# Earlier small loads and reciprocals, spread transposes and a longer gap fill in an eight-core hybrid block

**Trace summary.** The page is one execution under the profiler, slowest core; times in us unless marked ns, Lnnn a source line. Parts: engine busy times, 40 slices in busy tenths (PEclk is TensorE's granted clock), DMA queues, the critical chain, the costliest instruction groups (busy, mean ns, idle before and its releaser), DMA issues. The chain is left out here.

```text
span 693.6 us, 14321 instructions; the slowest of 8 cores (686.8 to 693.6 us)
## 1 busy us (share of the span) xinstructions
PE 637.1 (92%) x5587; PEld 382.3 (55%) x5587; DVE 531.8 (77%) x739; ACT 434.9 (63%) x819; POOL 164.8 (24%) x328
## 2 busy tenths in 40 slices
PE   6979699999999999999999999699999799897987
PEld 3866243335435454344544445243697788786867
DVE  4776769898999999999999999461377697767632
ACT  2554454587888888888888888569815243543151
POOL 2116073210203202022130141320632323111010
PEclk8999889999999999999999999889999999999989
DMA  6687701491001810008235011110110000000000
GB/s 198 211 261 172 185 10 61 110 144 26 19 3 32 168 37 4 18 9 156 70 95 172 16 36 47 62 47 2 68 71 1 1 0 2 1 1 0 1 31 30
DMA packets 25195, 44.74 MB, mean 65 GB/s; under 512 B 7272, under 2 KB 13544, under 8 KB 23464
## 3 DMA queue, kind: packets, MB, share of 16 engines
q1 hardware_dynamic: 24552, 41.68, 23.3%
q10 hardware_dynamic: 576, 2.16, 1.1%
HBM read 26.39 MB, written 13.76 MB: 58 GB/s over the span
## 5 line engine op out<-in xcount | busy, mean ns | idle before, releaser
L1052 ACT ACTIVATE prob<-p_score 128x512 f32<-128x512 f32 x512 | 277.6, 605 | 52.6 <-PE p_score L1075 48.1
L911 DVE TENSOR_REDUCE part_max<-p_peak 128x2 f32<-128x1024 f32 x224 | 268.6, 1216 | 20.0 <-PE p_peak L1111 16.9
L1111 PE MATMUL p_peak<-k_op,q_op 48*128 48x512 f32 (+3 forms) x640 | 194.5, 420 | 0.0
L1075 PE MATMUL p_score<-q_op,k_op 50*128 50x512 f32 (+2 forms) x603 | 189.3, 407 | 1.6 <-DVE part_max L911 1.2
L1139 PE MATMUL p_out<-prob,v_op 128*32 128x256 f32 (+2 forms) x2136 | 170.7, 396 | 1.9 <-ACT o_t L1039 1.0
L1075 PEld LDWEIGHTS p_score<-q_op,k_op 50*128 50x128 f32 x603 | 88.0, 185 | 92.7 <-DVE part_max L911 46.9
L1111 PEld LDWEIGHTS p_peak<-k_op,q_op 48*128 48x128 f32 x640 | 87.8, 185 | 12.2 <-issue 11.7
L851 POOL TENSOR_SCALAR_AFFINE_SELECT prob<-prob 128x256 f32<-128x256 f32 (+1 forms) x112 | 49.2, 457 | 158.5 <-ACT prob L1052 158.5
L1139 PEld LDWEIGHTS p_out<-prob,v_op 128*32 128x32 f32 x2136 | 43.3, 108 | 77.8 <-issue 33.2
L1843 PE MATMUL d_y<-down_half,d_hidden 128*128 128x256 f32 x576 | 74.6, 290 | 3.6 <-DVE d_hidden L1567 3.6
L1843 PEld LDWEIGHTS d_y<-down_half,d_hidden 128*128 128x128 f32 x576 | 72.5, 197 | 4.7 <-DVE d_hidden L1567 4.6
(11 more groups left out here) (171 smaller groups left out, 687.9 us busy)
## 6 DMA issues: line engine op xcount, KB each, us to landing
q_op<-q_parts SPq DMA_DIRECT2D x18, 256.0 KB, 7.3
k_op<-k_parts SPq DMA_DIRECT2D x18, 256.0 KB, 8.1
ctx<-o_t SPq DMA_DIRECT2D x16, 256.0 KB, 3.6
q_parts<-a_parts SPq DMA_DIRECT2D x8, 384.0 KB, 4.8
k_parts<-a_parts SPq DMA_DIRECT2D x8, 384.0 KB, 5.9
x_early<-in_x SPq DMA_DIRECT2D x4, 512.0 KB, 6.4
x_all<-in_x SPq DMA_DIRECT2D x4, 512.0 KB, 4.8
num<-ctx SPq DMA_DIRECT2D x16, 128.0 KB
```

Of the source, the lines that this page charges most:

```text
L911: dve.tensor_reduce(part_max[:, g, 2 * p:2 * p + 2, at], tile, AX.X, ALU.max)\
L1052: act.activation(prob[:, i % ST.PBUF, par, :], bank_of(u, z, s, par), ACT.Exp, scale=SCALE)\
L1075: return pe.matmul(out[:, at:at + n], k_op[z][half(par, ROWS), p, kb * P:(kb + 1) * P], q_op[z][half(par, ROWS), p, q0:q0 + n], start=True ...
L1111: return pe.matmul(bank[:, at:at + n], q_op[y][half(par, PROD), p, q0:q0 + P], k_op[y][half(par, PROD), p, key:key + n], start=start, stop ...
```

**Timings so far.**

| what | value |
|---|---|
| time, median of 3 runs | 696.33 us (694.9 to 697.15) |
| the profiled execution | 695.35 us |
| its span (slowest core, core 5) | 693.6 us |
| spans of the eight cores | 686.8 to 693.6 us |
| busy: TensorE, VectorE, ScalarE, GpSimd | 637.1, 531.8, 434.9, 164.8 us |
| granted clock, mean of each core | 0.970 to 0.980 |
| reduction of one step's peaks, x224 | 268.6 us, mean 1216 ns |
| transposes of the shift, x64 | median 199 ns each |
| first peaks of attention's lead | from about 62 us |
| TensorE at step 36 of the last unit, and at lead step -8 | about 442.9 us, 114.87 us |

**Task.**

```python
x = x + attn_a(layernorm(x))   # causal attention, 16 heads of 16, sequence 2048, W_o and b_o
x = x + ffn(layernorm(x))      # W_exp, butterfly, gelu, butterfly, W_con
x = x + attn_b(layernorm(x))   # decayed running sum of x, mixed; sigmoid(r Wr) * ((v Wv) Wo)
x = x + ffn(layernorm(x))      # the same feed-forward again
```

**Modification.** The change has five parts. The loads of square and w_r move from the SyncE queue, behind the last block's copies, to the ScalarE queue in the second block of projection. The reciprocals of the third unit's last group and of the last unit's first group move from steps 23 and 21 of the last unit to steps 15 and 16, and the load of the inverse for the first block from step 24 to 17. The four transposes of a group's shift are done one a step over four steps, and the send follows the fourth. The gap between projection and attention has 16 fill matmuls where it had 12. The load of the second x tile is requested once the first has landed.

```diff
--- before.py
+++ after.py
@@ -25,7 +25,7 @@
 NBLK = BATCH * BPS
 POSTS = NBLK // 2
 EPS = 1e-5
-GAP_FILL = 12
+GAP_FILL = 16
 COPY_BEHIND = 0
 EARLY_FILL = 18, 5
 LEAD_WARM = (0,), (0, 1)
@@ -374,6 +374,7 @@
         def _(sp):
             sp.dma_start(x_in[:, 0], x_tiles[0]).then_inc(x_loaded[0], 16)
             sp.dma_start(k.w_raw[:], w.W_qkv).then_inc(k.w_loaded, 16)
+            sp.wait_ge(x_loaded[0], 16)
             sp.dma_start(x_in[:, 1], x_tiles[1]).then_inc(x_loaded[1], 16)
 
             def late_inputs(j):
@@ -510,6 +511,8 @@
             def late_inputs():
 
                 act.dma_start(k.exp_cols[:], w.exp_cols).then_inc(k.rest_loaded, 16)
+                act.dma_start(k.square[:], w.square).then_inc(k.square_loaded, 16)
+                act.dma_start(k.w_r[:], w.Wr).then_inc(k.square_loaded, 16)
 
             def turn(b, j):
                 t = b * BPS + j
@@ -667,10 +670,10 @@
         free_banks = [p_o[:]] + [p_s[:, i] for i in range(ST.RING)]
         N, G = ST.n, GROUPS
         SENDS = GH
-        LAST_INVERSES = 21, 34, 55
+        LAST_INVERSES = 15, 16, 34, 55
         FETCH = {(UNITS - 2, 30): "wo", (UNITS - 2, 32): "x0", (UNITS - 2, 34): "w0", (UNITS - 2, 36): "w1",
                  (UNITS - 2, 38): "w2", (UNITS - 2, 40): "w3", (UNITS - 2, 43): "x1", (UNITS - 2, 46): "x2",
-                 (UNITS - 2, 49): "x3", (UNITS - 1, 12): "num0", (UNITS - 1, 24): "inv0", (UNITS - 1, 29): "num1",
+                 (UNITS - 2, 49): "x3", (UNITS - 1, 12): "num0", (UNITS - 1, 17): "inv0", (UNITS - 1, 29): "num1",
                  (UNITS - 1, 36): "inv1"}
         CONVERT = 34, 36, 38, 40
 
@@ -703,11 +706,11 @@
         def inverses_due(s, u, before, after):
 
             for v, rel, g in ST.due("inv_store", s, u, before, after):
-                if v < UNITS - 1:
+                if v < UNITS - 1 and (v, g) != (UNITS - 2, G - 1):
                     yield v, g
-            for g, at in enumerate(LAST_INVERSES):
+            for i, at in enumerate(LAST_INVERSES):
                 if (u, s) == (UNITS - 1, at):
-                    yield u, g
+                    yield (u, i - 1) if i else (u - 1, G - 1)
 
         def bank_of(u, z, s, par):
 
@@ -718,12 +721,13 @@
 
         def turns_due(s, u, before, after):
 
-            for v, rel, g in ST.due("shift_turn", s, u, before, after):
-                if v or g > 1:
-                    yield v, rel, g
-            for g, at in enumerate(LEAD_TURNS):
-                if (u, s) == (0, at):
-                    yield 0, 0, g
+            for b in range(4):
+                for v, rel, g in ST.due("shift_turn", s - b, u, before, after):
+                    if v or g > 1:
+                        yield v, rel, g, b
+                for g, at in enumerate(LEAD_TURNS):
+                    if (u, s) == (0, at + b):
+                        yield 0, 0, g, b
 
         def parts_out(eng):
 
@@ -739,9 +743,7 @@
             apart(sp)
             for i in range(ST.PIECES):
                 direct_copy(k, sp, BPS - 1, i)
-            sp.dma_start(k.square[:], w.square).then_inc(k.square_loaded, 16)
             store_parts(k, sp, 0, BPS - 1)
-            sp.dma_start(k.w_r[:], w.Wr).then_inc(k.square_loaded, 16)
             sp.wait_ge(k.masks_made, 7)
             ones_rows(k, sp, 0)
 
@@ -784,9 +786,11 @@
                         wait(sp, peak_ready, N * (v - 1))
                         apart(sp)
                     operand_load(k, sp, v, (z + rel) % 2, i)
-                for v, rel, g in turns_due(s, u, before, after):
+                for v, rel, g, b in turns_due(s, u, before, after):
+                    if b < 3:
+                        continue
                     y = (z + rel) % 2
-                    sp.wait_ge(turn_done, G * v + g + 1)
+                    sp.wait_ge(turn_done, 4 * (G * v + g + 1))
                     apart(sp)
                     for par in range(2):
                         rows = slice(par * HALF + PROD, par * HALF + ROWS)
@@ -883,7 +887,7 @@
 
                     c = (G * v + g) * 6
                     pool.wait_ge(max_ready, G * v + g + 1)
-                    wait(pool, turn_done, G * v + g)
+                    wait(pool, turn_done, 4 * (G * v + g))
                     apart(pool)
                     pool.tensor_scalar(big[:], neg_max[:], 4097.0, None, ALU.mult).then_inc(split_step, 1)
                     pool.wait_ge(split_step, c + 1)
@@ -977,16 +981,14 @@
                     wait(dve, split_step, 6 * (G * v + g))
                     dve.tensor_reduce(neg_max[:], part_max[:, g].rearrange("p h (w x) -> p h w x", x=SLOTS),
                                       AX.X, ALU.max, negate=True).then_inc(max_ready, 1)
-                for v, rel, g in turns_due(s, u, before, after):
+                for v, rel, g, b in turns_due(s, u, before, after):
                     dve.wait_ge(split_step, 6 * (G * v + g + 1))
-                    if (v, g) != (0, 0):
+                    if b == 0 and (v, g) != (0, 0):
 
                         y = (g - 1) % 2
                         dve.wait_ge(shift_sent[y], 16 * SENDS * ((G // 2) * v + (g + 1 if y == 0 else g) // 2))
-                    for b in range(4):
-                        last = dve.transpose(shift_turned[:, b], shift_cols[32 * b:32 * b + 32]
-                                             .rearrange("q e p r a -> q (e p r a)"))
-                    last.then_inc(turn_done, 1)
+                    dve.transpose(shift_turned[:, b], shift_cols[32 * b:32 * b + 32]
+                                  .rearrange("q e p r a -> q (e p r a)")).then_inc(turn_done, 1)
                 for v, g in inverses_due(s, u, before, after):
                     dve.wait_ge(sums_spread[g % 2], 16 * ((G // 2) * v + g // 2 + 1))
                     wait(dve, inv_stored[g % 2], 16 * ((G // 2) * v + g // 2))
```

**Forecast.** The prediction took TensorE's own path as the bound, at two stops: attention's lead and the last unit. Minus 4.5 us (first stop), minus 9 (last unit) and minus 1 (spread transposes) gave minus 14.5 us, 682 us, range 674 to 689.

**After the run.** The kernel now needs 2.3% more time.

| | before | changed |
|---|---|---|
| time, median | 696.74 us (694.9 to 698.14) | 714.56 us (708.47 to 716.57) |
| ratio | | 1.023, 95% interval 1.016 to 1.029: slower than before, by more or less than 2% not decided |
| span of the profiled execution | 693.6 us (core 5) | 706.8 us (core 0) |
| granted clock, mean of each core | 0.970 to 0.980 | 0.941 to 0.957 |

A forecast was written before the change was run, and what follows sets the result against it.

The forecast's parts named there:

- The first stop: Lead of attention: TensorE's 7.0 us wait for w_r goes, 9.5 us with its clock; minus 4.5 us after costs.
- 2.5 us of it come back at the up matrix's transposes: Lead: TensorE arrives some 6 us earlier and waits about 2.5 us for GpSimd's last up-matrix sum, ending at 110.7 us.
- about 2.5 us of clock: Behind each of TensorE's two stops: the lowered clock was estimated to cost about 2.5 us, from the stretched matmuls.
- Two us for the moved 0.79 MB: Projection: the moved loads enter a stretch with DMA engines busy 0.94 of the time; plus 2 us.
- 0.9 us for the fills: Gap between projection and attention: four more fill matmuls add 0.9 us, as twelve took 2.76 us.
- minus 0.6 us for the second x tile: Start of projection: the second x tile's later request frees the first loads; minus 0.6 us.
- The five terms of the first stop: Lead and projection: minus 9.5, plus 2.5, plus 2, plus 0.9 and minus 0.6 us, given together as minus 4.5 us.
- The last unit: minus 9 us: Last unit: earlier reciprocals and inverse load remove TensorE's 6.4 us wait for first_context and 2.5 us of slow clock.
- The spread transposes: minus 1 us: Shift turns: VectorE's total stays, some of it hidden where a step has slack; minus 1 us over fourteen groups.
- the send still lands ahead of the group's first score: Shift turns: the send, later because of the spread transposes, should still land before the group's first score; no cost counted.
- The strongest way to the other side: Both stops re-form behind other waits, late sends stall each group half a microsecond, with fills and fuller DMA: 702 us; slower 0.02.
- both stops: TensorE's waits: 7.0 us for w_r in attention's lead, and 6.4 us for first_context in the last unit.

**Why the prediction was wrong.**

The prediction was 682 us, faster, with 0.95 for faster; measured were 714.56 us against 696.74 us, a ratio of 1.023. Two parts of the change made the kernel slower, each by some 11 us, and both to a large part by leaving TensorE at half clock. The first is the earlier load of square and w_r. It took away TensorE's stop of 7 us in attention's lead, but that stop had hidden another chain, and behind the stop that appeared in its place TensorE ran at half clock for 20 to 48 us. With these loads moved alone the kernel took 708.19 us against 697.34 us, ratio 1.015. The second is the spreading of the shift's transposes: with the four transposes back in one step the changed kernel took 701.39 us, ratio 1.006 in place of 1.023, some 12 us less. Which of the two is the larger is not told apart.

**The first stop: the wait for w_r goes, 9.5 us with its clock, 2.5 us of it come back at the up matrix's transposes.** This step failed twice. First, the lead is also bounded by ScalarE's products and GpSimd's sums; the last sum starts at 110.70 us before and at 111.37 us after (slowest cores). The prediction saw this end and asked only about its last consumer, at lead step -8. GpSimd works in its own order, and the split of group 1's maxima stands among those sums, at 102.8 to 104.4 us before; its consumer is VectorE's turn at lead step -16. Before, VectorE came there at 107.19 us and found it done. After, it came at 101.1 us, waited 4.09 us, and TensorE stopped 4.36 us. With that turn moved to step -10 the stop moved to step -8, 5.9 us long on the slowest core, where TensorE waits for ScalarE's copies of the down matrix; with the four transposes back in one step as well it was still 3.7 us. Before, these copies ended at 111.18 us and TensorE asked at 114.87 us: as long as they end there, TensorE can gain no more than 3.7 us in the lead. Second, the price of a stop was taken as its length and about 2.5 us of clock, from the stop of 7 us, behind which the clock was low for 10.2 us. The new stop, though shorter, had half clock on the slowest core from 106 to 147 us. The step from the up matrix's transposes to the first context copy then took 38.6 us there where it had taken 26.5.

That the clock, and not the work, took this time is shown by a kernel with the loads moved alone and 18 fill matmuls in the place of the new stop: in one execution of one program, five cores kept full clock and took 26.5 us for that step, three fell and took 37.8 to 39.2 us. That is some 12 us for one fall. As a kernel it took 706.35 us, ratio 1.010 (1.002 to 1.018), so the fills are not shown to help: the cores that fell set its time. The Trainium skill's page "TensorE: Matmul & The Clock Gate", section "HAM oscillation — how this bites in real kernels", says that a wait between bursts of matmuls can send the array back to the low clock so that the next burst starts cold. The trace agrees as to the fall: behind the stop of 4.36 us the granted clock went from 1.00 to 0.50. The same page of the Trainium skill, under "What's actually happening", lets the full clock return soon once the engine is busy again; here TensorE was busy 35.95 of 37 us from 110 to 147 us and stayed at 0.50, and the measurement decides.

**Two us for the moved 0.79 MB, 0.9 us for the fills, minus 0.6 us for the second x tile.** With the loads alone projection grew by 2.7 us in the median of the cores, in the changed kernel by 3.4 us. The load's term was near. The 16 fills took 3.40 us where 12 took 2.76 us on the slowest cores, but the medians over the cores are 3.6 and 3.7 us, so no cost of the fills stands out. The first transposes of projection came at 11.5 us in the median where they had come at 11.7 us, so the x tile's gain was not found. These two were not tried alone. By the ratios the kernel lost some 16 us; the loads (10.5), the turns (12) and the inverses (minus 8.6) make some 14, and the 2 us left are within what separate comparisons can tell. The five terms of the first stop, as the prediction lists them, add to minus 4.7 us and not to its minus 4.5, which changes nothing here.

**The last unit: minus 9 us.** This step held in mechanism and, within the noise, in size. GpSimd's product waited for the inverse and had held up everything behind it. In the kernel with the reciprocals and the inverse's load moved alone it started at 431.77 us, TensorE's wait of 6.4 us was gone, the granted clock from 446 to 456 us was 1.00 where it had been 0.54, and the ratio was 0.988, some 8.6 us less (690.99 against 698.93 us; by the ratio's interval 2.6 to 14.6 us). The stretch from group 2's to group 3's context copy of the last unit took 26.2 to 26.3 us on every core, in this kernel and in the changed one, where before it took 34.4 to 35.9 us. The gain was there and was buried under two losses.

**The spread transposes: minus 1 us, and the send still lands ahead of the group's first score.** No wait of TensorE for the send stands in front of a score. What failed is the list of its consumers: the transposes write one buffer, and the first transpose of the next group waits until the send before it has read that buffer. At a unit's boundary group 3's turn stands at step 31 and group 0's at step 36. Spread, the send left at step 34 instead of 31, with two steps to the next turn where there had been five. VectorE waited 1.8 us for it, TensorE 1.6 us, at three boundaries, and half clock followed behind most of these stops: 10.2 to 20.5 us in all on each core between 160 and 440 us, against none with the four transposes in one step. On the slowest cores the stretch from the first to the twelfth context copy went from 263.1 to 273.3 us, and back to 262.7 us with the transposes in one step.

**The strongest way to the other side.** It was put at 702 us with 0.02 for slower. It had both stops form again because transfers still land late, and the late sends stall each group by half a microsecond. The transfers landed in time: the stop in the lead formed again behind GpSimd's own order of work, and the one in the last unit did not. The late sends did stall TensorE, at three boundaries and not at each group, and through the buffer, not the score. What a new stop does to the clock was left out at both places.

What stays open is why the half clock behind the new stop held for 20 to 48 us and that behind the longer old stop for 6.5 to 10.2 us. The length of the stop does not decide it: with the 18 fills the cores that fell had stops of 1.1 to 1.5 us, and of those that kept the clock two had 1.7 and 1.9 us. Its place in the lead does not decide it alone either: with the second turn at step -10 and the transposes in one step, one core had 10.2 us of half clock behind a stop of 4.0 us at step -8, and another 41.0 us behind one of 3.7 us at the same step. No run told apart which work behind the stop brings the clock back.

**What to carry to other kernels.**

Before crediting the removal of a wait, walk each other engine's queue through the same stretch and ask, for every consumer that would arrive early, when its producer is done; the chain that the wait had hidden sets what can be gained (here 3.7 us of 9.5), and a moved stop can cost more than the one removed. When a send out of a reused buffer is delayed, its consumers are the reader of the data and the next writer of the buffer. In a kernel on eight cores price a stop of TensorE with a long fall of the clock on at least one core, as the slowest core sets the time.

**What the runs showed of the hardware.**

In the lead of the kernels with the loads moved, the cores whose clock fell had stops of 1.1 to 6.6 us and then 6.8 to 48 us of half clock, all but two of them more than 20 us, with TensorE busy nearly throughout (134 matmuls in 30 us where a core at full clock issued 245). In the kernel before, a stop of 6.6 to 7.8 us at an earlier step of the lead was followed by 6.5 to 10.2 us. Of eight cores with the same program and nearly the same stop, three fell and five did not, and their spans differed by 8 to 14 us. With fills in most of the stop five cores of the profiled execution kept the clock, and the kernel's time was still set by those that fell.
